# Decoder layer on eight cores: half of the attention output projected ahead, a new order of the cross-attention, row numbers moved in the expert lookup

**Profiler page.** How to read it: one execution, slowest core, us unless ns; L and a number is a source line. 1 busy time by engine, 2 the same in 40 slices (tenths; PEclk the granted TensorE clock), 3 DMA queues, 4 the chain that set the end, 5 groups by cost and what they waited for, 6 DMA issues and landing times. The chain is left out here.

```text
span 590.4 us, 11862 instructions; the slowest of 8 cores (586.6 to 590.4 us)
## 1 busy us (share of the span) xinstructions
PE 524.1 (89%) x4318; PEld 443.5 (75%) x4318; DVE 486.4 (82%) x1603; ACT 361.1 (61%) x679; POOL 146.9 (25%) x168
## 2 busy tenths in 40 slices
PE   1999999999999999999788999498599899599778
PEld 1467888878888788878567887277497799499676
DVE  4668888898889888897757756899999999998960
ACT  2348788878888788878534442236954962962710
POOL 3042333333333333323042000010440250071000
PEclk9999999999999999999979778589599899989979
DMA  6332112111111121157059200000000000000000
GB/s 157 116 83 59 39 42 42 42 38 36 39 33 40 33 41 41 28 142 238 2 184 320 107 1 2 0 2 2 2 2 1 12 3 2 1 13 2 1 11 9
DMA packets 19766, 29.05 MB, mean 49 GB/s; under 512 B 6396, under 2 KB 14332, under 8 KB 19324
## 3 DMA queue, kind: packets, MB, share of 16 engines
q1 hardware_dynamic: 19708, 28.30, 18.1%
HBM read 18.72 MB, written 1.05 MB: 33 GB/s over the span
## 5 line engine op out<-in xcount | busy, mean ns | idle before, releaser
L298 PE MATMUL b_ps_s<-g_trig_r,b_uv 128*128 128x512 f32 x384 | 112.1, 400 | 0.6 <-DVE g_room L610 0.6
L537 DVE CUSTOM_DVE_ANT_0 b_sx<-b_ps_s,b_odd 128x512 f32<-128x512 f32 x128 | 83.2, 687 | 27.9 <-ACT b_odd L430 26.3
L447 ACT CAST b_pT<-b_ps_t 128x512 fp32r<-128x512 f32 x128 | 68.9, 591 | 31.0 <-PE b_ps_t L309 30.7
L574 DVE TENSOR_TENSOR b_pT<-b_ps_t,b_pT 128x512 fp32r<-128x512 f32 x128 | 81.8, 680 | 1.7 <-ACT b_pT L447 1.7
L438 ACT ACTIVATE b_probs<-b_sx,b_nmax 128x1024 f32<-128x1024 f32 x64 | 73.9, 1155 | 11.3 <-DVE b_nmax L541 10.7
L298 PEld LDWEIGHTS b_ps_s<-g_trig_r,b_uv 128*128 128x128 f32 x384 | 67.6, 189 | 12.0 <-DVE g_room L610 1.0
L324 PE MATMUL b_ps_o<-b_pT,g_vr 128*128 128x512 f32 x256 | 69.9, 396 | 1.1 <-DVE b_pT L574 0.7
L309 PE MATMUL b_ps_t<-g_ident,b_probs 128*128 128x128 f32 x512 | 66.6, 273 | 3.2 <-ACT b_probs L438 3.1
L309 PEld LDWEIGHTS b_ps_t<-g_ident,b_probs 128*128 128x128 f32 x512 | 59.3, 141 | 13.4 <-ACT b_probs L438 5.8
L1575 PE MATMUL f_ps_w<-f_colw,f_rowhot 128*128 128x32 bf16 x1536 | 42.5, 182 | 23.9 <-ACT g_bench L1662 14.3
L1575 PEld LDWEIGHTS f_ps_w<-f_colw,f_rowhot 128*128 128x128 bf16 x1536 | 41.3, 100 | 26.4 <-issue 17.9
(11 more groups left out here) (224 smaller groups left out, 887.7 us busy)
## 6 DMA issues: line engine op xcount, KB each, us to landing
g_ks<-g_room SPq DMA_DIRECT2D x64, 64.0 KB, 2.3
g_dn<-in_f_dnT_dram SPq DMA_DIRECT2D x1, 4096.0 KB, 18.4
g_up<-in_f_up_dram SPq DMA_DIRECT2D x1, 4096.0 KB, 29.8
g_qv<-g_km SPq DMA_DIRECT2D x64, 32.0 KB
g_bench<-in_f_wqT_dram SPq DMA_DIRECT2D x1, 2048.0 KB, 10.5
a_x<-in_x_dram SPq DMA_DIRECT2D x4, 256.0 KB, 5.2
g_qu<-g_xrT SPq DMA_DIRECT2D x32, 32.0 KB, 2.0
g_qu<-g_x SPq DMA_DIRECT2D x32, 32.0 KB, 2.0
```

Of the source, the lines that this page charges most:

```text
L298: nc.tensor.matmul(ps_s[:, s % 2, w, :], uv[:, u, pu, w, q], trig_r[:, pt, w, :], start=(n == 0), stop=False)
L447: nc.scalar.copy(pT[:, h % 2, 0, 4 * g:4 * g + 4, i * P:(i + 1) * P], ps_t[:, g, :].rearrange("p (j n) -> p j n", j=4)).then_inc(hi_done, 1)
L537: nc.vector.tensor_tensor_reduce(out=sx[:, s % 2, n * PAIRS:(n + 1) * PAIRS], in0=ps_s[:, s % 2, 0, :], in1=odd[:, s % 2, :], scale=1.0, s ...
L574: nc.vector.tensor_tensor(pT[:, h % 2, 1, at[0], at[1]], ps_t[:, g, :].rearrange("p (j n) -> p j n", j=4), pT[:, h % 2, 0, at[0], at[1]].b ...
```

**Timings so far.**

- time, median of 3 runs: 611.55 us (593.4 to 633.98)
- time of the profiled execution: 592.22 us
- its span on the slowest core: 590.4 us
- busy on that core: TensorE, VectorE, ScalarE, GpSimd: 524.1, 486.4, 361.1, 146.9 us
- granted TensorE clock, mean of a core: 0.925 to 0.933

**Task.**

```python
def _L0_xattn_ref(x, y, padding_mask, Wq, bq, Wkv, bkv, qn_w, qn_b, kn_w, kn_b, Wo, bo):   # y: 77 context rows
    q = (x @ Wq.T + bq).reshape(b, s1, h, d)                  # 16 heads of 16
    kv = (y @ Wkv.T + bkv).reshape(b, s2, 2, h, d)
    k, v = (kv[:, :, 0], kv[:, :, 1])
    q = _ln(q, qn_w, qn_b) * scale                            # layer norm of each head
    k = _ln(k, kn_w, kn_b)
    attn = jnp.einsum('bihd,bjhd->bhij', q, k)
    attn = jnp.where(padding_mask[:, None, None, :], attn, -jnp.inf)
    p = jax.nn.softmax(attn, axis=-1)
    ctx = jnp.einsum('bhij,bjhd->bihd', p, v).reshape(b, s1, c)
    return ctx @ Wo.T + bo

def _L0_ffn_ref(x, norm_w, wq, keys, expert_down, expert_up):
    x_norm = x * inv * norm_w
    sim = jnp.einsum('bthpd,hkpd->pbthk', (x_norm @ wq).reshape(B, T, HEADS, 2, DIM_KEY), keys)
    s1, i1 = jax.lax.top_k(sim[0], K)                         # K = 16 of 64 keys, 8 heads, two sides
    s2, i2 = jax.lax.top_k(sim[1], K)
    final_scores, pk = jax.lax.top_k(all_pair_sums(s1, s2), K)
    hidden = gelu(jnp.einsum('btd,bthkd->bthk', x_norm, expert_down[final_idx])) * relu(final_scores)
    return jnp.einsum('bthk,bthkd->btd', hidden, expert_up[final_idx])

x = x + _L0_attn_ref(_layernorm(x), ...)                      # self-attention with relative positions
x = x + _L0_xattn_ref(_layernorm(x), ctx_1024, mask_BxS2_bk0, ...)
x = x + _L0_ffn_ref(_layernorm(x), ...)
```

**Patch.** Six things change. The context's key and value projections go into the scores' buffer, before the transposes of the last step, the key transposes come after the last context product, and the scaling of the transposed keys (`finish`) moves to the start of the cross-attention. Half of the self-attention output (eight heads) is transposed and projected before the other half is ready. TensorE and VectorE take the query pieces in another order, with the first scores after three query transposes and the first softmax before the last query's scaling. The pieces of softmax, context and output are interleaved anew, so that tile 0's normalisation and key scores come after half of tile 2's transposes (before: in the midst of tile 3's), and pieces of tile 1 move behind them; each half of the scores is signalled by itself, and ScalarE loads its Exp and Sqrt tables once more. In the experts, the column and row numbers come after 6 of the 16 position searches of the next tile, and the one-hots after 7 (before: both after 10). For the last tile the first two products come before the third row one-hot.

```diff
-                    pe.wait_ge(rot_done, 2 * H * CHUNKS)
-                    pe.wait_ge(ctx_ready, H // HG - 1)
-                    keys.project(pe, 0, ps_a)
+                    pe.wait_ge(nmax_ready, STEPS - 1)
+                    keys.project(pe, 0, ps_s[:, 0, 0, :])
+                if s == KEYS_AT + QTILES:
+                    keys.transposes(pe, ps_t[:, 1, :])
                 if 1 <= s <= STEPS:
...
                 if s == KEYS_AT:
-                    keys.project(pe, 1, ps_a)
-                if s == KEYS_AT + 3:
-                    keys.transposes(pe, ps_a)
+                    keys.project(pe, 1, ps_s[:, 0, 1, :])
                 if chunk_due(s) is not None:
...
                 if group_due(s) is not None:
-                    if s > KEYS_AT:
-                        keys.transposed(pe)
                     back(group_due(s))
...
                 if s == KEYS_AT + 1:
-                    keys.normalise(dve, ps_a)
+                    keys.normalise(dve, ps_s[:, 0, 0, :], ps_s[:, 0, 1, :])
                 if group_due(s) is not None:
...
         for k in range(KC):
-            mm = nc.tensor.matmul(ps[0:S2, n, 0:D], w["yT"][:, k, :], w["wkv"][:, k, n * D:(n + 1) * D],
+            mm = nc.tensor.matmul(ps[0:S2, 0:D], w["yT"][:, k, :], w["wkv"][:, k, n * D:(n + 1) * D],
                                   start=(k == 0), stop=(k == KC - 1))
...
     def transposes(self, pe, ps):
-        pe.wait_ge(self.v_ready, 1)
+        self.ps = ps
         pe.wait_ge(self.kx_ready, 1)
         for c in range(KC):
-            mm = self.nc.tensor.transpose(ps[:, 0, c * S2:(c + 1) * S2], self.kx[0:S2, c * P:(c + 1) * P], self.ident[0:S2, 0:S2])
+            mm = self.nc.tensor.transpose(ps[:, c * S2:(c + 1) * S2], self.kx[0:S2, c * P:(c + 1) * P], self.ident[0:S2, 0:S2])
         mm.then_inc(self.kx_tr, 1)
-
-    def transposed(self, pe):
-        pe.wait_ge(self.kT_ready, 1)
...
-    def normalise(self, dve, ps):
-        nc, w, k_st, kT, kT_r = self.nc, self.w, self.k_st, self.kT, self.kT_r
+    def normalise(self, dve, ps_k, ps_v):
+        nc, w, k_st = self.nc, self.w, self.k_st
         steps = [0]
...
         dve.wait_ge(self.consts, CONSTS * 16)
-        dve.wait_ge(self.kv_ready, 2)
-        then(nc.vector.tensor_tensor(self.kx[0:S2, :], ps[0:S2, 0, 0:D], w["bias_k"][0:S2, :], ALU.add))
+        dve.wait_ge(self.kv_ready, 1)
+        then(nc.vector.tensor_tensor(self.kx[0:S2, :], ps_k[0:S2, 0:D], w["bias_k"][0:S2, :], ALU.add))
         then(nc.vector.tensor_reduce(k_st[0:S2, 0, :], kv, AX_X, ALU.add))
...
         nc.vector.tensor_reduce(k_st[0:S2, 1, :], ksq, AX_X, ALU.add).then_inc(self.var_ready, 1)
+        dve.wait_ge(self.kv_ready, 2)
         nc.vector.memset(self.v_sb[0:S2, :, DH:DH + 1], 1.0)
-        nc.vector.tensor_tensor(self.v_sb[0:S2, :, 0:DH], ps[0:S2, 1, 0:D].rearrange("p (h d) -> p h d", d=DH),
+        nc.vector.tensor_tensor(self.v_sb[0:S2, :, 0:DH], ps_v[0:S2, 0:D].rearrange("p (h d) -> p h d", d=DH),
                                 w["bias_v"][0:S2, :].rearrange("p (h d) -> p h d", d=DH), ALU.add).then_inc(self.v_ready, 1)
...
         nc.vector.tensor_tensor(kv, kv, k_st[0:S2, 2, :].unsqueeze(2).to_broadcast(wide), ALU.mult).then_inc(self.kx_ready, 1)
+
+    def finish(self, dve):
+        nc, w, kT, kT_r = self.nc, self.w, self.kT, self.kT_r
         dve.wait_ge(self.kx_tr, 1)
-        nc.vector.tensor_scalar(kT, ps[:, 0, 0:KC * S2].rearrange("p (c s) -> p c s", c=KC),
+        nc.vector.tensor_scalar(kT, self.ps[:, 0:KC * S2].rearrange("p (c s) -> p c s", c=KC),
                                 w["lnw"][:, 2:3], w["lnw"][:, 3:4], ALU.mult, ALU.add).then_inc(self.kT_ready, 1)
...
         carrier = sb("d_carrier", [P, 1])
+        ps_y = ctx.enter_context(nc.psum_tensor("d_ps_y", [P, HALF], F32))
         ps_s = ctx.enter_context(nc.psum_tensor("d_ps_s", [P, NG, HALF], F32))
...
         ps_o = ctx.enter_context(nc.psum_tensor("d_ps_o", [P, HALF], F32))
-        ps_y = ctx.enter_context(nc.psum_tensor("d_ps_y", [P, HALF], F32))
...
+            keys.finish(dve)
             for i in range(QTILES):
...
                                         w["lnw"][:, 0:1], w["lnw"][:, 1:2], ALU.mult, ALU.add).then_inc(qT_ready, 1)
-
-            query(0)
-            query(1)
-            query_sums(0)
-            query_norm(0)
-            query(2)
-            query_sums(1)
-            query_affine(0)
-            query_norm(1)
-            query(3)
-            query_sums(2)
-            query_affine(1)
-            query_norm(2)
-            query_sums(3)
-            query_affine(2)
-            query_norm(3)
-            query_affine(3)
...
+            query(0)
+            query(1)
+            query_sums(0)
+            query(2)
+            query_norm(0)
+            query_sums(1)
+            query(3)
+            query_affine(0)
+            query_norm(1)
+            query_sums(2)
+            query_affine(1)
+            query_norm(2)
+            query_sums(3)
+            query_affine(2)
+            query_norm(3)
             softmax(0)
+            query_affine(3)
             softmax(1)
...
             copy_cT(0)
+            result(0)
+            norm_result(0)
             softmax(3)
-            result(0)
             context(1)
-            copy_cT(1)
-            norm_result(0)
-            result(1)
-            norm_result(1)
...
             then(best_keys(nc, top, sim))
-            then(positions_of_best(nc, top, topi, sim))
+            copy_cT(1)
+            positions_of_best(nc, top, topi, sim, range(8))
+            result(1)
             context(2)
+            positions_of_best(nc, top, topi, sim, range(8, 12))
+            norm_result(1)
+            copy_cT(2)
+            then(positions_of_best(nc, top, topi, sim, range(12, GS)))
             then(next_keys(nc, top, sim))
-            copy_cT(2)
+            result(2)
             context(3)
             then(positions_of_next(nc, top, topi, sim))
-            result(2)
             copy_cT(3)
...
             act.wait_ge(consts, CONSTS * 16)
-            for i in range(QTILES):
-                act.wait_ge(aT_ready, i + 1)
-                nc.scalar.copy(aT[:, i, :, :].rearrange("p c n -> p (c n)"), ps_s[:, i, D:2 * D]).then_inc(aT_copied, 1)
+            act.wait_ge(aT_ready, 1)
+            nc.scalar.copy(aT[:, :, 0, :], ps_s[:, :, D:D + P]).then_inc(aT_copied, 1)
+            for n, bank in enumerate((ps_t[:, 0, :], ps_o)):
+                act.wait_ge(aT_ready, n + 2)
+                nc.scalar.copy(aT[:, 2 * n:2 * n + 2, 1, :], bank[:, 0:2 * P].rearrange("p (i n) -> p i n", i=2)).then_inc(aT_copied, 1)
...
             square(0)
+            square(1)
             query_deviation(0)
-            square(1)
+            square(2)
+            query_deviation(1)
+            query_high(0)
+            square(3)
             copy_km(1)
-            query_deviation(1)
-            square(2)
-            query_high(0)
             query_deviation(2)
-            square(3)
             query_high(1)
             query_deviation(3)
-            copy_km(2)
+            query_high(2)
             nc.scalar.activation(spare[:, 1:2], w["eps2"][:, 0:1], ACT.Exp)
-            for i in range(2, QTILES):
-                query_high(i)
-            copy_km(3)
...
             exp(0)
-            for i in range(QTILES - 1):
-                copy_pT(i, range(NG))
-                exp(i + 1)
+            query_high(3)
+            copy_km(2)
+            copy_km(3)
+            copy_pT(0, range(NG))
+            exp(1)
+            copy_pT(1, range(NG))
+            exp(2)
             nc.scalar.activation(spare[:, 2:3], w["eps2"][:, 0:1], ACT.Sqrt)
             deviation(0, r_var, r_sd)
-            copy_pT(QTILES - 1, range(1))
+            nc.scalar.activation(spare[:, 0:1], w["eps2"][:, 0:1], ACT.Exp)
+            weigh(0)
+            copy_pT(2, range(2))
+            exp(3)
+            nc.scalar.activation(spare[:, 3:4], w["eps2"][:, 0:1], ACT.Sqrt)
+            for hf in range(2):
+                act.wait_ge(sim_ready, hf + 1)
+                nc.scalar.copy(sim[:, hf * FH:(hf + 1) * FH, :].rearrange("p g k -> p (g k)"), ps_s[:, hf, :]).then_inc(sim_copied, 1)
+            copy_pT(2, range(2, NG))
+            copy_pT(3, range(1))
             deviation(1, r_var, r_sd)
-            weigh(0)
-            copy_pT(QTILES - 1, range(1, 2))
-            for hf in range(2):
-                act.wait_ge(sim_ready, 1)
-                nc.scalar.copy(sim[:, hf * FH:(hf + 1) * FH, :].rearrange("p g k -> p (g k)"), ps_s[:, hf, :]).then_inc(sim_copied, 1)
-            copy_pT(QTILES - 1, range(2, NG))
-            deviation(QTILES - 2, r_var, r_sd)
-            for i in range(1, QTILES - 1):
-                weigh(i)
-            deviation(QTILES - 1, r_var, r_sd)
-            nc.scalar.activation(spare[:, 3:4], w["eps2"][:, 0:1], ACT.Gelu)
-            weigh(QTILES - 1)
+            copy_pT(3, range(1, NG))
```

(116 more changed lines are left out.)

**Outcome.** Faster: a run takes 0.7% less time than it did.

The changed kernel takes 588.24 us (median of 9 runs, 586.14 to 590.7) where the kernel before takes 593.31 us. The ratio of the two is 0.993, with a 95% interval of 0.990 to 0.996: faster by about 4 us. (Some of the nine runs of before were disturbed by a lower clock on one die, up to 633.98 us; the ratio leaves them out.) The profiled execution of the changed kernel took 590.6 us, with cores from 578.5 to 588.8 us; before they lay between 586.6 and 590.4 us.

What follows compares the result with a forecast made beforehand. No engine fills the 85 us between self-attention and experts; the order of pieces mostly ends waits. 592.2 - 4 (barrier) - 1.2 - 1.5 (experts) gives about 586 us, 1% faster; range 578 to 603.

Steps and rivals of the forecast that it cites:

- 4 us at the barrier between cross-attention and experts: Cross-attention, up to the barrier: of the key search's lead, 4 us counted as left there, the rest given back.
- 2.7 us in the experts: Experts: 1.2 us from earlier row numbers plus 1.5 us from the last tile's products before the third row one-hot.
- The step on the queries: Query stage: first softmax at 317 instead of 321.29, 4 us earlier in all, about 3 us from the first residual sum.
- The step on the key search: Key search: start from 360.04 to about 352; TensorE's work behind and VectorE's added 2 us leave 4 us at the barrier.
- The term that was too small: Key search to last scaling: tile 1's pieces add about 2 us on VectorE, with some new waits on TensorE.
- The step on the experts: Experts: row one-hots start about 1.5 us sooner, VectorE gains 1.2 us; last tile's earlier products gain 1.5 us.
- the way to the other side: Tail before the barrier: key scores no earlier, table loads and moved pieces add about 5 us, 597 us; slower by over 2%: 0.06.

**Why the forecast was right, and which steps of it missed.**

The forecast was 586 us, 1% faster, and the kernel took 588.24 us, 0.7% faster. Direction and rough size were right, the size in part by luck, as the steps below show. The sum was 4 us at the barrier between cross-attention and experts, and 2.7 us in the experts; 2.0 and 1.2 us were measured there (medians of the eight cores).

**The main cause of the gain is the start of the cross-attention, with the experts second.** The context products of the last head no longer stand behind TensorE's wait for the normalised keys (a wait of 2.57 us before and 1.55 us after, on core 7), and half of the attention output is projected while the other half is still being scaled. From the mask step of the key normalisation to the first residual sum the changed kernel takes 8.7 us, the kernel before 11.9: 3.2 us, where 3 were forecast (on two cores, at a clock of 0.84, it was 10.4 us). With the experts' part alone in the kernel before, the time fell to 0.996 of it (0.994 to 0.998), and the stretch from the barrier to the end by 1.2 us. With the start and the order of the queries changed as well it fell to 0.989 (0.985 to 0.993), so these two together gain; that it is the start is read from the stages, as the query stage behind it is no shorter there (18.7 us against 18.2). With the start alone the time fell to 0.985, with too wide an interval (0.974 to 0.997) for a size, and in its trace 1.5 us of the lead was lost again in the query stage (19.7 us against 18.2). What lies between start and experts gave a little back in the changed kernel too: by medians of the cores 0.5 us in the query stage and 0.7 us from the first softmax to the barrier.

**The step on the queries missed.** It was said that the first softmax would come 4 us earlier: 3 from the start, and more from the new order of the queries. It came 2.1 us earlier (median of the cores, 320.3 to 318.2 us). VectorE's wait of 2.2 us for the third query's transposes is gone, and on the two cores that kept the full clock the stage fell from 18.2 to 15.6 us. On the other six it took 18.7 to 20.1 us. What changed there is TensorE: with less work in a row it waits in between (1.8 us for the first normalised tile, 1.4 us for a query), and its granted clock over the stage was 0.76 to 0.82, where the old order had 0.95 to 1.00. The forecast had no term for the clock. The waits alone do not tell which cores fall: a core that kept the clock had the same 1.8 us. With 34 spare transposes put into the waits just ahead, which compute nothing that is used, six cores ran the stage at 1.00, and the median stage fell from 18.8 to 15.6 us; the kernel's time, 0.987 of before (0.983 to 0.991), is not clearly below the changed kernel's 0.993 (0.990 to 0.996). The Trainium skill ("TensorE: Matmul & The Clock Gate", "What's actually happening") says that activity releases the throttle of the clock, and that the same kernel can run a different number of matmuls at the lower level from run to run; the trace agrees, with 15.6 and 18.8 us for the same instructions on two cores of one execution. With the new order of the queries alone in the kernel before the time fell to 0.995 (0.991 to 0.999); its trace stood at a clock of 0.81 in the experts too, where nothing was changed, so what the order does to the clock by itself stays open.

**The step on the key search was right on the lead and wrong on what is left of it.** The key scores of tile 0 were to come much earlier, at about 352 us; they came at 349.4 instead of 359.4. It was also said that this is mostly given back, because TensorE's work behind them is not gone: 4 us were to be left at the barrier. In truth all that the new interleaving won was given back: from the first softmax to the barrier it is 63.4 us, and 62.8 before. The term that was too small is the lengthening of the search, put at 4 us (8 us of lead, 4 of them left) and measured at 7.2 (22.3 to 29.5 us). Of this, 1.8 us is VectorE's added work for tile 1 (forecast: 2); the rest is waiting for TensorE, whose output projections stand behind other work now: 6.3 us in the median of the cores, where the kernel before had 1.0. These waits go with the clock: 9.6 us on the two cores that ran the search at 0.58, where a context product of 32 matmuls in front of such a projection took 6.5 us, and 5.4 to 5.7 us on the three at 0.69, where it took 4.0 to 4.1 us. With the old order of these pieces put back and everything else changed, the kernel took 0.989 of the time before (0.985 to 0.993), the changed kernel 0.993 (0.990 to 0.996): the interleaving, the largest part of the change, gains nothing that can be measured. With half of the context products of tiles 2 and 3 left out, the search took 27.1 us and the waits 4.1 us, so these products are a cause; what would be left without the other half, no run shows.

**The step on the experts named a gain of the right size ahead of the last tile, by another way than the one that the trace shows.** Row numbers come earlier after the barrier by 1.5 us (20.3 to 18.8 us from the barrier). They were to start ScalarE's row one-hots 1.5 us sooner, and so to end VectorE's wait for the last tile's weights, 1.2 us. Neither happened: ScalarE's first row one-hot begins 23.1 us behind the barrier before and 23.3 us after, and the wait, 1.2 or 1.4 us before, is 1.8 us on every core. Still the last tile's column numbers come 1.5 us earlier (160.4 to 158.9 us from the barrier). What shrank is VectorE's work: its nine sums of key pairs (three each for tiles 1 to 3) take 8.5 us in all before and 6.4 us after. The largest of the three takes 0.61 us or about 1.7 us. Over the cores 13 of 24 are long before and 2 of 24 after, and the long ones all have a multiplication of GpSimd beside them for 1.2 to 1.7 us (some short ones have one beside them too, for 0.6 us). For tile 2, core 7 before and core 7 after:

```profile
475.35 3.81 POOL L1815 TENSOR_TENSOR g_bench<-g_room,g_bench 128x512 f32<-128x512 f32 x3
...
477.96 1.68 DVE L835 TENSOR_TENSOR g_cand<-g_top 128x448 f32<-128x448 f32 x1
```

```profile
472.85 2.50 POOL L1842 TENSOR_TENSOR g_bench<-g_room,g_bench 128x512 f32<-128x512 f32 x2
...
475.42 0.61 DVE L833 TENSOR_TENSOR g_cand<-g_top 128x448 f32<-128x448 f32 x1
```

That the gain came out near the 1.2 us of the forecast is therefore luck. That GpSimd is what lengthens the sums is read from the overlap and was not tried. For the last tile, 1.5 us was set down for two products ahead of the third row one-hot. The first product does come 2.5 us earlier (14.6 instead of 17.2 us after the last tile's column numbers begin), but from the first product to the last it now takes 12.1 instead of 10.3 us, as the one-hot stands between the second and third: net 0.8. Behind the last product the cores need 16.9 us at a clock of 1.00 and 18.4 to 18.6 us at 0.89 to 0.91; three cores of before and four of after have the longer time, which hides a part of the gain.

**What the forecast gave as the way to the other side** was a longer tail with the added table loads and no earlier key scores, at 597 us. The tail did grow, by more than the 5 us named, but the key scores came early enough to pay for it. Of the two added loads of ScalarE's tables the second, for the square root, stands in front of the copies of the key scores that the search waits for. On six cores TensorE's scores came later still, and ScalarE waited 0.3 to 0.5 us for them. On cores 0 and 2 the load was the later: on core 0 TensorE had the scores done at 351.24 us, and the copies began when the load and the small instruction behind it had ended.

```profile
347.54 3.70 PE L1418 MATMUL d_ps_s<-g_km,g_xrT 128*128 128x512 f32 x8
...
350.56 1.28 ACT L1224 ACT_TABLE_LOAD   x1
351.85 0.20 ACT L1224 ACTIVATE d_spare<-g_room 128x1 f32<-128x1 f32 x1
351.96 1.05 ACT L1227 COPY g_ctx<-d_ps_s 128x512 f32<-128x512 f32 x2
```

Without it the second copy could have begun at about 351.3 instead of 352.4 us, so the load cost the search about 1.1 us on these two cores; this is an estimate from these rows.

The Trainium skill ("ScalarE: Activation LUTs", "What ACT_TABLE_LOAD costs") gives 1283 ns for a load and 1380 ns more for a drain. The trace has 1.28 us for the load and the next instruction 0.01 us behind it; of the drain it shows nothing here, and the measurement decides.

**What to carry to other kernels.**

Bringing a piece of work ahead is worth only what is left at the next point where all engines meet: sum the stretch to that point for each engine, and ask what of the work now behind the piece will be waited for by the engine that was busy there without a pause. When a new order gives TensorE more waits, its old durations can't be kept in the sum; look at the granted clock of the stretch on every core, not on one, and price it at both levels. Spare matmuls in waits just ahead held the clock here, in waits that were long enough to take them; that the whole kernel gains by it is not shown.

**What was not expected of the hardware.**

One execution had the same instructions of the query stage at 15.6 us on two cores and up to 20.1 us on others; what differs in the trace is the granted clock (1.00 and 0.76). With the spread of the key search (28.6 to 32.7 us) a part of this reached the end: the cores of the changed kernel lie 10.3 us apart (578.5 to 588.8), those of the kernel before 3.8, and as the time is that of the slowest core, the fastest core's gain of 8 us counts for nothing. In the key search the mean granted clock was 0.58 to 0.69 on every core after and 0.59 to 0.61 before, so it is mostly spent at the lower level; the context product of 32 matmuls that stands in front of the first output projection took 6.50 us there on core 0 and 4.01 us on core 1. VectorE's sums of key pairs, the same instructions, took 0.61 or about 1.7 us, by where GpSimd's multiplications lay.
